# Second-layer products spread over the steps, last sums with V ahead of them, first k on a second DMA queue

### What is the reference?

```python
def stablemax3(logits):                 # s(x) = cubic series, per row, after the row's maximum is taken off
    logits = logits - jnp.max(logits, axis=-1, keepdims=True)
    s = _stablemax3_s(logits)           # x >= 0: 1 + x(1 + x/2 (1 + x/3)); else 1 / (1 - x(1 - x/2 (1 - x/3)))
    return s / jnp.sum(s, axis=-1, keepdims=True)

def _L0_attn_ref(x, w_qkv, w_out, b_out):
    qkv = (x @ w_qkv.T).reshape(B, S, 3, H, hd)
    q, k, v = jnp.transpose(qkv, (2, 0, 3, 1, 4))
    attn = stablemax3(jnp.einsum('bhsd,bhtd->bhst', q, k) * hd ** -0.5)
    out = jnp.einsum('bhst,bhtd->bhsd', attn, v)
    return jnp.transpose(out, (0, 2, 1, 3)).reshape(B, S, D) @ w_out.T + b_out

def _L0_ffn_ref(x, k0, k1, k2, s0, s1, s2):     # _conn_dense: x @ where(kernel, 1, -1)
    h = jnp.concatenate([x, -x], axis=-1)
    h = relu(s0 * _conn_dense(k0, h)) * 2       # 256 -> 512
    h = relu(s1 * _conn_dense(k1, h)) * 2       # 512 -> 512
    return s2 * _conn_dense(k2, h)              # 512 -> 128

mod = (_silu(c) @ wmod).reshape(8, 6, 1, -1)
sa, ca, ga, sb, cb, gb = (mod[:, i] for i in range(6))
ga = (2 * (ga >= 0) - 1) * jnp.maximum(jnp.abs(ga), 0.25)      # gb likewise
h = _layernorm(x) * (1 + ca) + sa
x = x + ga * _L0_attn_ref(h, w_qkv, w_out, b_out)
h = _layernorm(x) * (1 + cb) + sb
x = x + gb * _L0_ffn_ref(h, k0, k1, k2, s0, s1, s2)
```

### What was edited?

The table of the other products is written anew: place a is no longer used up to batch 7, and each step from 2 to 12 that has second-layer or y work has one chunk at c and one at d. In the steps after the last group, half of l1_2 and all of l1_3 come behind the last sums with V, and y behind x1. ACT, no longer DVE, copies V out of PSUM. In the start, the two gate products move behind k's product, and k's parts are written and the first quad's KH is read from ACT's DMA queue. QH has a semaphore of its own, which the scores wait for; the logits wait for QL and KH alone. Two of Vq's copies on POOL come a step later.

```diff
--- before.py
+++ after.py
@@ -52,41 +52,43 @@
 AHEAD = 7
 BEHIND = 2
 AV_BEHIND = 5
-LOADS = 6
+LOADS = 4
 FIRST = -1
 CHUNKS = 4
 assert CHUNKS == KC == TB
 
 
 
+
 MAIN = [
-    ("hT", 1, [(0, "a", 4)]), ("q", 1, [(0, "c", 4)]), ("k", 1, [(1, "c", 4)]),
-    ("l1_0", -2, [(3, "a", 1), (3, "c", 1), (3, "d", 1), (4, "a", 1)]),
-    ("l1_1", -2, [(4, "c", 1), (4, "d", 1), (5, "a", 1), (5, "c", 1)]),
-    ("l1_2", -2, [(6, "a", 1), (6, "c", 1), (6, "d", 1), (7, "a", 1)]),
-    ("x1", -1, [(8, "a", 4)]),
-    ("l1_3", -2, [(9, "a", 1), (9, "c", 1), (9, "d", 1), (10, "a", 1)]),
-    ("y", -2, [(10, "c", 1), (10, "d", 1), (11, "a", 1), (11, "c", 1)]),
-    ("v", 1, [(12, "c", 4)]), ("h2T", -1, [(13, "c", 4)]),
-    ("l0_0", -1, [(14, "a", 4)]), ("l0_1", -1, [(14, "c", 4)]),
-    ("l0_2", -1, [(15, "a", 4)]), ("l0_3", -1, [(15, "c", 4)]),
+    ("hT", 1, [(0, "c", 4)]), ("q", 1, [(0, "d", 4)]), ("k", 1, [(1, "d", 4)]),
+    ("l1_0", -2, [(2, "c", 1), (2, "d", 1), (3, "c", 1), (3, "d", 1)]),
+    ("l1_1", -2, [(4, "c", 1), (4, "d", 1), (5, "c", 1), (5, "d", 1)]),
+    ("l1_2", -2, [(6, "c", 1), (6, "d", 1), (7, "c", 1), (7, "d", 1)]),
+    ("x1", -1, [(8, "c", 4)]),
+    ("l1_3", -2, [(9, "c", 1), (9, "d", 1), (10, "c", 1), (10, "d", 1)]),
+    ("y", -2, [(11, "c", 1), (11, "d", 1), (12, "c", 1), (12, "d", 1)]),
+    ("v", 1, [(13, "c", 4)]), ("h2T", -1, [(13, "d", 4)]),
+    ("l0_0", -1, [(14, "c", 4)]), ("l0_1", -1, [(14, "d", 4)]),
+    ("l0_2", -1, [(15, "c", 4)]), ("l0_3", -1, [(15, "d", 4)]),
 ]
 MISC = {b: MAIN for b in range(FIRST, B - 1)}
 MISC[B - 1] = [
-    ("l1_0", -2, [(0, "a", 1), (0, "c", 1), (0, "d", 1), (1, "a", 1)]),
-    ("l1_1", -2, [(1, "c", 1), (1, "d", 1), (2, "a", 1), (2, "c", 1)]),
-    ("l1_2", -2, [(3, "a", 1), (3, "c", 1), (3, "d", 1), (4, "a", 1)]),
-    ("l1_3", -2, [(4, "c", 1), (4, "d", 1), (5, "a", 1), (5, "c", 1)]),
-    ("y", -2, [(6, "a", 1), (6, "c", 1), (6, "d", 1), (7, "a", 1)]),
-    ("x1", -1, [(8, "a", 4)]), ("h2T", -1, [(11, "c", 4)]),
-    ("l0_0", -1, [(12, "a", 4)]), ("l0_1", -1, [(12, "c", 4)]),
-    ("l0_2", -1, [(13, "a", 4)]), ("l0_3", -1, [(13, "c", 4)]),
-    ("l1_0", -1, [(14, "a", 1), (14, "c", 1), (14, "d", 1), (15, "a", 1)]),
+    ("l1_0", -2, [(0, "c", 1), (0, "d", 1), (1, "c", 1), (1, "d", 1)]),
+    ("l1_1", -2, [(2, "c", 1), (2, "d", 1), (3, "c", 1), (3, "d", 1)]),
+    ("l1_2", -2, [(4, "c", 1), (4, "d", 1), (5, "c", 1), (5, "d", 1)]),
+    ("l1_3", -2, [(6, "c", 1), (6, "d", 1), (7, "c", 1), (7, "d", 1)]),
+    ("x1", -1, [(8, "c", 4)]),
+    ("y", -2, [(9, "c", 1), (9, "d", 1), (10, "c", 1), (10, "d", 1)]),
+    ("h2T", -1, [(11, "d", 4)]),
+    ("l0_0", -1, [(12, "c", 4)]), ("l0_1", -1, [(12, "d", 4)]),
+    ("l0_2", -1, [(13, "c", 4)]), ("l0_3", -1, [(13, "d", 4)]),
+    ("l1_0", -1, [(14, "c", 1), (14, "d", 1), (15, "c", 1), (15, "d", 1)]),
 ]
+
 MISC[B] = [
-    ("l1_1", -2, [(0, "a", 2), (0, "c", 2)]), ("l1_2", -2, [(1, "a", 2), (1, "c", 2)]),
-    ("l1_3", -2, [(2, "a", 2), (2, "c", 2)]), ("y", -2, [(3, "a", 2), (3, "c", 2)]),
-    ("x1", -1, [(8, "a", 4)]), ("h2T", -1, [(11, "c", 4)]),
+    ("l1_1", -2, [(0, "c", 4)]), ("l1_2", -2, [(2, "c", 2), (4, "d", 2)]), ("l1_3", -2, [(5, "c", 4)]),
+    ("x1", -1, [(8, "a", 4)]), ("y", -2, [(8, "c", 4)]), ("h2T", -1, [(11, "c", 4)]),
     ("l0_0", -1, [(12, "a", 4)]), ("l0_1", -1, [(12, "c", 4)]),
     ("l0_2", -1, [(13, "a", 4)]), ("l0_3", -1, [(13, "c", 4)]),
     ("l1_0", -1, [(14, "a", 2), (14, "c", 2)]), ("l1_1", -1, [(15, "a", 2), (15, "c", 2)]),
@@ -97,13 +99,13 @@
 ]
 
 
-BY_DVE = ("x1", "v", "y")
+BY_DVE = ("x1", "y")
 
 
 MAIN_AT = {"xbg": 6, "wog": 5, "den_sq": 6, "den_inv": 7, "att": 7, "st2": 9, "mv2": 10, "rs2": 11, "x1n": 11,
            "w2g": 8, "st1": 6, "mv1": 7, "rs1": 9, "xn": 10}
 AT = {b: MAIN_AT for b in range(FIRST, B)}
-AT[B - 1] = MAIN_AT | {"w2g": 4, "st2": 8, "mv2": 9, "rs2": 9, "x1n": 9}
+AT[B - 1] = MAIN_AT | {"w2g": 4, "mv2": 9, "rs2": 10, "x1n": 10}
 AT[B] = MAIN_AT | {"w2g": 2, "st2": 8, "mv2": 8, "rs2": 9, "x1n": 9}
 AT[B + 1] = MAIN_AT | {"w2g": 0}
 TAIL = ("att", "x1n")
@@ -257,6 +259,7 @@
         s_rows = sem("s_rows")
         s_mrow = [sem(f"s_mrow{g}") for g in range(NQ)]
         s_qk = [sem(f"s_qk{g}") for g in range(NQ)]
+        s_qh = [sem(f"s_qh{g}") for g in range(NQ)]
         s_ot = sem("s_ot")
         s_gat = [sem(f"s_gat{g}") for g in range(2)]
         s_vq = sem("s_vq")
@@ -329,6 +332,23 @@
         block = ctx.enter_context(nc.Block())
 
 
+        def write_parts(eng, name, beta):
+            src, dst, places = (SQ, parts_q, PLACES_Q) if name == "q" else (SK, parts_k, PLACES_K)
+            for a in range(PARTS):
+                if a == 0:
+                    eng.wait_ge(s_hi, 2 * beta + "qk".index(name) + 1)
+                else:
+                    eng.wait_ge(s_taken[name], beta + 1)
+                for place in places[a]:
+                    to = dst[:, :, :, place].rearrange("g e d r s -> (g e d) r s")
+                    eng.dma_start(to, src[:, a, :].bitcast(F32)).then_inc(s_parts[name], 16)
+
+        def read_parts(eng, to, of, g, s_done):
+            for e in range(2):
+                eng.dma_start(to[ROWS * e:ROWS * e + R_PROD, 2 * g:2 * g + 2, :].bitcast(F32),
+                              of[g, e].rearrange("d c r s -> (d c) (r s)")).then_inc(s_done[g], 16)
+
+
         def pe_setup(pe):
             pe.wait_ge(s_id, 2)
             pe.wait_ge(s_silu, 3)
@@ -342,12 +362,14 @@
                 mm = nc.tensor.matmul(MB[:, 64 + n * B:64 + (n + 1) * B], wm[:, i * D:(i + 1) * D], csil,
                                  start=True, stop=True)
             mm.then_inc(s_modp, 1)
+            pe.wait_ge(s_mod, 1)
+            pe.wait_ge(s_wcp, 1)
+
+        def pe_gates(pe):
             for n, i in enumerate((2, 5)):
                 mm = nc.tensor.matmul(SA[0:B, 1, n * D:(n + 1) * D], csil, wm[:, i * D:(i + 1) * D],
                                       start=True, stop=True)
             mm.then_inc(s_gatep, 1)
-            pe.wait_ge(s_mod, 1)
-            pe.wait_ge(s_wcp, 1)
 
         def misc_product(pe, b, i, chunks):
             name, off = MISC[b][i][:2]
@@ -422,6 +444,7 @@
                     return
                 beta, g, r, tb = group(m)
                 if m % QUAD == 0 and h == 0:
+                    pe.wait_ge(s_qh[g], (beta + 1) * 2 * 16)
                     pe.wait_ge(s_mrow[g], (beta + 1) * 2 * PARTS * 16)
                 if m == 0:
                     if h == 0:
@@ -490,6 +513,8 @@
             maxima_across(m)
             logits(m + 1, 0, (0,) if alone(m + 1) else (0, 1))
             misc("d")
+            if b == FIRST and n == 1:
+                pe_gates(pe)
 
         @block.tensor
         def _(pe):
@@ -542,6 +567,10 @@
                             need(act, s_parts[name], beta * 4 * 16)
                             nc.scalar.activation(dst[:, 0, :], bank, ACT.Copy, scale=SCALE if name == "q" else 1.0)\
                                 .then_inc(s_hi, 1)
+                        elif name == "v":
+                            need(act, s_vq, NQ * beta)
+                            nc.scalar.activation(Vn[:, :, :, :].rearrange("p t h d -> p (t h d)"), bank, ACT.Copy)\
+                                .then_inc(s_taken["v"], 1)
                         elif name == "h2T":
                             need(act, s_made["l0_3"], beta)
                             nc.scalar.activation(h2T[:, :], bank, ACT.Identity, scale=mod[:, 3, beta:beta + 1],
@@ -574,6 +603,11 @@
                 nc.scalar.activation(den, den, ACT.Square).then_inc(s_dsq, 1)
             prob_of(s - BEHIND)
             take("d")
+            if b == FIRST and n == 1:
+                write_parts(nc.scalar, "k", 0)
+                act.wait_ge(s_kone, 1)
+                act.wait_ge(s_parts["k"], 4 * 16)
+                read_parts(nc.scalar, KH, parts_k, 0, s_qk)
 
         @block.scalar
         def _(act):
@@ -713,10 +747,6 @@
                         need(dve, s_x1k, beta)
                         need(dve, s_x1n, beta)
                         nc.vector.tensor_tensor(x1[:, :, :], bank4, xb[:, :, :], ALU.add).then_inc(s_taken["x1"], 1)
-                    elif name == "v":
-                        need(dve, s_vq, NQ * beta)
-                        nc.vector.tensor_copy(Vn[:, :, :, :].rearrange("p t h d -> p t (h d)"), bank4)\
-                            .then_inc(s_taken["v"], 1)
                     else:
                         need(dve, s_x1k, beta + 1)
                         need(dve, s_out, 16 * beta)
@@ -835,8 +865,8 @@
                 nc.gpsimd.tensor_scalar(x1k[:, :, :], x1[:, :, :], 1.0, 0.0, ALU.mult, ALU.add).then_inc(s_x1k, 1)
             if n in (1, 5):
                 v_in(b, 2 if n == 1 else 3)
-            if n in (13, 14):
-                v_in(b + 1, n - 13)
+            if n in (14, 15):
+                v_in(b + 1, n - 14)
             if at(s, "wog", -1, b, n):
                 pool.wait_ge(s_gA, 16 * b)
```

(26 more changed lines are left out.)

### What does the profiler show before the change?

How to read it: one execution, slowest core, us unless ns; L and a number is a source line. 1 busy time by engine, 2 the same in 40 slices (tenths; PEclk the granted TensorE clock), 3 DMA queues, 4 the chain that set the end, 5 groups by cost and what they waited for, 6 DMA issues and landing times.

```text
span 815.7 us, 9550 instructions
## 1 busy us (share of the span) xinstructions
PE 671.9 (82%) x2897; PEld 245.7 (30%) x2897; DVE 666.8 (82%) x814; ACT 589.6 (72%) x531; POOL 585.8 (72%) x348
## 2 busy tenths in 40 slices
PE   4577877777889987998889987998889989968657
PEld 2222222222223332234223422233223423412324
DVE  6789989999989899899989899889889998872020
ACT  2046778787978789787978698867878797888221
POOL 6237777789867987789768977798768977789010
PEclk9999979787999999999999999989999999989959
DMA  4532112411241042212241044103141220001100
GB/s 150 154 104 92 42 45 79 148 47 46 82 149 47 8 125 96 70 47 58 80 147 46 26 116 149 47 7 81 57 135 45 59 69 8 22 7 30 29 1 13
DMA packets 41110, 56.35 MB, mean 69 GB/s; under 512 B 7852, under 2 KB 24516, under 8 KB 41060
## 3 DMA queue, kind: packets, MB, share of 16 engines
q1 hardware_dynamic: 41060, 55.76, 22.6%
HBM read 32.06 MB, written 18.89 MB: 62 GB/s over the span
## 4 chain that ended last, share of the span: by engine, by line
PE 49%; DVE 21%; issue 16%; ACT 11%; DMA 1%; SPq 1%; POOL 0%; DVEq 0%; ACTq 0%; POOLq 0%
PE MB L395 13%; DVE mx L678 9%; PE OP L476 8%; DVE cub L667 8%; PE SA L455 7%; PE Z L435 6%; ACT prob L527 4%; PE MB L404 4%; ACT sq L516 3%; PE MB L388 2%; PE SA L395 2%; ACT hid L553 2%; PE MB L369 2%; ACT hT L538 1%; DVE x L715 1%
## 5 line engine op out<-in xcount | busy, mean ns | idle before, releaser
L814 POOL TENSOR_TENSOR cub<-cub 128x2048 f32<-128x2048 f32 x128 | 460.5, 3601 | 124.2 <-DVE cub L667 124.1
L516 ACT ACTIVATE sq<-Z,shift 128x1024 f32<-128x1024 f32 x256 | 284.3, 1113 | 155.9 <-PE Z L435 150.8
L678 DVE TENSOR_REDUCE mx<-SA 128x2 f32<-128x1024 f32 (+1 forms) x278 | 307.2, 1106 | 58.9 <-PE SA L455 57.7
L667 DVE SCALAR_TENSOR_TENSOR cub<-sq,Z 128x1024 f32<-128x1024 f32 x256 | 309.6, 1210 | 12.8 <-ACT sq L516 12.8
L527 ACT ACTIVATE prob<-cub 128x2048 f32<-128x2048 f32 x128 | 243.9, 1906 | 0.0
L455 PE MATMUL SA<-KH,QL 64*128 64x512 f32 x496 | 151.3, 543 | 59.9 <-DVE mx L678 49.1
L435 PE MATMUL Z<-QH,KH 64*128 64x512 f32 x512 | 140.5, 530 | 43.6 <-DVE cub L667 42.1
L476 PE MATMUL OP<-prob,Vq 128*16 128x512 f32 x1024 | 149.2, 657 | 0.0
L395 PE MATMUL MB<-hid,W 128*128 128x512 f32 x216 | 123.1, 658 | 1.0 <-ACT hid L553 0.6
L435 PEld LDWEIGHTS Z<-QH,KH 64*128 64x128 f32 x512 | 54.0, 201 | 207.7 <-DVE cub L667 127.4
L455 PEld LDWEIGHTS SA<-KH,QL 64*128 64x128 f32 x496 | 57.3, 203 | 192.9 <-DVE mx L678 118.4
(11 more groups left out here) (116 smaller groups left out, 391.4 us busy)
## 6 DMA issues: line engine op xcount, KB each, us to landing
parts_q<-SQ SPq DMA_DIRECT2D x32, 256.0 KB, 2.6
parts_k<-SK SPq DMA_DIRECT2D x32, 256.0 KB, 2.7
QL<-parts_q SPq DMA_DIRECT2D x64, 128.0 KB, 2.7
QH<-parts_q SPq DMA_DIRECT2D x64, 128.0 KB, 2.8
KH<-parts_k SPq DMA_DIRECT2D x64, 128.0 KB, 2.8
nd<-OT SPq DMA_DIRECT2D x128, 32.0 KB
xa<-L_attn_x SPq DMA_DIRECT2D x8, 256.0 KB, 4.1
QH<-mp SPq DMA_DIRECT2D x128, 4.0 KB
```

Source lines behind the costliest of these rows:

```text
L516: nc.scalar.activation(sq[:, h, :], Z[:, h, :], ACT.Square, bias=shift[:, 0:1]).then_inc(s_sq, 1)
L667: nc.vector.scalar_tensor_tensor(cub[:, m % RING, h, :], sq[:, h, :], CUB_ADD, Z[:, h, :], ALU.add, ALU.mult).then_inc(s_cv, 1)
L678: nc.vector.tensor_reduce(to, unit_bank(m, u)[:, heads[0]:heads[-1] + 1, :], AX_X, ALU.max)\
L814: nc.gpsimd.tensor_tensor(ff, ff, ff, ALU.mult).then_inc(s_fp, 1)
```

### What were the times without the change?

| | |
|---|---|
| median of 3 runs | 818.46 us (815.92 to 824.74) |
| profiled execution | 817.56 us, span 815.7 us |
| granted TensorE clock, mean | 0.944 of full speed |
| PE busy | 671.9 us (82%) |
| DVE busy | 666.8 us (82%) |
| ACT busy | 589.6 us (72%) |
| POOL busy | 585.8 us (72%) |
| chain that ended last, by engine | PE 49%, DVE 21%, issue 16%, ACT 11% |

### Faster or slower?

Run time went down by 3.5%.

The changed kernel takes 790.14 us (median of 4 runs, 786.48 to 794.67), the kernel before 818.63 us (4 runs, 815.92 to 824.74). The ratio is 0.9645, 95% interval 0.9568 to 0.9721: 3.5% faster. The profiled execution has a span of 784.6 us against 815.7, so 31.1 us less.

The account below looks back on a forecast made before the run. The prediction took write issues of one queue to bound the start, the slower of DVE and PE the middle, and PE's work and gaps around the last sums the end; 3 + 17 + 9 = 29 us off 818.5 gave 789.5 us, range 777 to 804.

Parts of the forecast that it names:

- the start: Stretch before the groups: k's writes on ACT's queue and gate products off the chain, gain about 3 us.
- the middle: Groups pass at the pace of the slower of DVE and PE; 16 us from evening steps, 1 from V's copy.
- the end: After the last group: earlier last sums, y's copy and perhaps a higher clock, gain about 9 us.
- evening the steps out: Middle: three-chunk steps take 5.9 us on PE, two-chunk steps 4.9, level with DVE; 16 us gained in all.
- taking V's copy off DVE: Middle: V's copy moves from DVE to ACT, which has more idle time; gain 1 us.
- the gain of a batch: Middle: 2.5 us net for each of about six and a half batches, 16 us.
- feared would fall with a busier PE: Slower case: lower clock plus chunks delaying Z and logits; middle loses 25 us, 833 us; slower by over 1%: 0.03.
- last sums 9 to 10 us earlier: End: only six chunks (5.7 us) stand ahead of the last sums with V, which come 9 to 10 us earlier.
- y's copy ahead of x1n: End: placing y's copy ahead of x1n gives about 1.5 us back.
- the clock 1 to 3 us: End: the filled gap of PE may keep the clock, low behind it before, worth 1 to 3 us.
- two products taken off the chain: Start: the two gate products, 0.95 us, leave the chain.
- about 2.5 us of issue go: Start: k's four writes issue on the ACT queue beside q's four, saving about 2.5 us of issue.

### Why was the prediction right in its sum, and where its steps were not?

The forecast was 789.5 us, 29 us less; measured were 790.14 us, and 31.1 us less in the profiled execution. The prediction priced three places: 17 us in the middle, 9 at the end, 3 at the start. They gave 23.5, 8.5 and -0.9. That two errors of 6.5 and 3.9 us largely cancel is luck.

**The middle: right place, too small.** The prediction read that a step with three second-layer chunks runs on PE alone for 5.9 us while DVE could go on after 4.9, and took 16 us for evening the steps out and 1 for taking V's copy off DVE. The middle gave 23.5 us: 27.6 from the fourth copy of hT to the last cubic, less 4.1 lost ahead of that copy. The term that was mis-sized is the gain of a batch: 2.5 us forecast, 4.1 measured (89.9 to 85.8).

The main cause of the measured gain is that DVE waits less for the logits whose maxima it takes: 35.7 us of such waits in 400 before, 18.8 after. The logits come sooner because fewer second-layer chunks pile up ahead of them in PE's queue. The timelines show PE doing its work in the order of the program, the logits have only one pair of banks, and DVE takes their maxima with just one cubic (1.2 us) in hand. A chunk of 1.05 us ahead of the logits eats that reserve; a chunk behind them is hidden under maxima and cubic. Before, chunks stood right ahead of either of a step's two logits, three in some steps; after, right ahead of one at most, and two in a step. That the place matters by itself is shown: with both chunks of a step moved behind the logits the kernel took 785.8 us, with both ahead of them 821.9 us, the same work in the same steps, and 85.3 against 91.0 us a batch where the granted clock was 1.00 in both.

How the 4.1 us part is not settled, for two reasons. The first is the clock, which the prediction feared would fall with a busier PE. It went the other way. From 220 to 620 us the mean granted clock was 0.97 before and, rounded, 1.00 after. Before, it fell from the higher to the lower of its two levels (2.4 and 1.2 GHz) six times in that stretch, after only once; the fall at 270 us before came behind a wait of PE for a cubic of 1.0 us, and the two passes of a chunk then took 2.07 us and not 1.05. In the batches with a granted clock of 1.00 the gain is 2.2 us (87.8, one batch, to 85.6), which is close to the forecast; the other 1.9 go with the clock. That is one batch of one trace for the kernel before. What makes it fall was not tried.

The second is that evenness and place were not parted cleanly. With two chunks in every such step, but one of them still at place a between Z and the logits, the period was 88.7 us, 1.0 less than with the old table and the same V copy (89.7) and 2.9 more than in the changed kernel. In its one batch with the clock at 1.00 that kernel took 86.1 us, only 0.5 more than the changed one and 1.7 less than the kernel before. And with only the old second-layer and y places put back, all else new, the period was 93.6 us, 3.7 more than before. So even counts, places and clock act together, and neither of the first two can be called the smaller part.

On this the Trainium skill (Perfetto Trace Analysis, Optimization Strategy) advises to find the gaps on the most-contended engine and what each waits for. This case's trace agrees that it leads to the cause: the gaps of DVE, 84% busy, are those waits for PE's logits. The share of PE, 83%, would not have told the two apart.

**V's copy on ACT: wrong reason.** The prediction gave it 1 us, for DVE's load. With the copy back on DVE the kernel took 806.4 us, 16 more. With the old table, the copy's engine is worth 0.2 us a batch; with the new one 2.7. The new table has h2T right behind v in one bank, and DVE's copy comes a step later: PE then stood still for 2.0 us in every batch. The copy by ACT is what makes the new table pay, not a relief for DVE.

**The end: right, its parts nearly so.** Forecast 9 us, measured 8.5; with the old order of the end put back the end took 68.9 us again in place of 60.0. The steps: last sums 9 to 10 us earlier forecast, 8.4 measured (22.1 to 13.7 us behind the last cubic); y's copy ahead of x1n 1.5 forecast, 1.3 measured (from the start of x1's product to that of x1n 5.53, then 6.85 us); the clock 1 to 3 us forecast, 1.7 measured. The passes behind x1n show the clock: the four transposes of h2T took 1.10 us and now 0.64, the two l0 products behind the first 3.41 us and now 2.43, the last one 1.11 and now 0.87. (From x1n to the second layer's first pass it is 2.1 us less, 11.5 and then 9.4; the other 0.4 us lie in x1n itself, on DVE.) The first l0 product still runs at the lower clock, 2.04 us. PE was idle for 2.7 us ahead of x1, and not 7.3, and for 2.2 ahead of h2T, and not 5.5; the mean granted clock there is 0.81 (746 to 755 us) against 0.55 (770 to 785). The Trainium skill (TensorE: Matmul & The Clock Gate, What's actually happening) has a clock that is throttled by default and released by activity, with two levels; by that rule, a filled gap keeps it up, and this trace agrees.

**The start: wrong.** Forecast were 3 us, for issues of k's writes beside q's on a second queue and for two products taken off the chain. Measured: nothing, the first cubic came 0.9 us later. The step that failed is "about 2.5 us of issue go": the last write was issued 1.3 us earlier, and its landing took 3.86 us and not 2.98, the read behind it 3.73 and not 3.25, so that it ended 0.2 us later than before. From 17 to 23 us the 16 DMA engines were full in both kernels (share 1.02 to 1.04, 340 to 380 GB/s), so the traces say that the bytes set the end of this stretch and not the issues; k put back on the first queue by itself was not run. The product of k, too, stood on the chain now, 1.56 us behind that of q. The rest of the 0.9 us comes with the new table: with the old one, and the same start, the reads landed as late (26.67 us), but the first cubic came at 46.0 us, 0.5 earlier than before, where the changed kernel has V's product (2.00 us at 38.93) on its chain. The Trainium skill (DMA: Bandwidth & Descriptors, Issuing engines are not separate DMA queues) says that DMAs of several issuing engines run on the same 16 engines and that only the time of initiating is saved. This trace agrees.

### What carries over to other kernels?

In a queue that works in order, extra work goes behind what the bottleneck engine waits for next, not ahead of it: with two chunks a step, behind or ahead was 5.7 us a batch at the same granted clock. Before a gain is put down to the order, compare stretches of equal granted clock: here that takes the gain of a batch from 4.1 to 2.2 us. Who empties a shared bank, and when in the step, belongs to the schedule: a copy moved to another engine can be worth nothing with one table and 16 us with the next. Before a second DMA queue is taken for a stretch, look at its DMA share: where that is near 1, as here, earlier issues may only make the landings longer.

### What did the runs show that was not expected?

**The batch ahead of the second layer went the other way.** From the third to the fourth hT copy, where no second-layer work runs, the time was 85.1 us before and 88.6 after; with both chunks at d 90.0, with both at c 91.0, with the old table and V by ACT 82.7. The mean granted clock from 120 to 220 us was 0.85, 0.81, 0.75, 0.69 and 0.86: those with the lower clock were slower. The clock is not all: with V copied by DVE this batch took 91.4 us at 0.80, with the old second-layer places 87.6 at 0.74. With the old order of the end, where the work up to here is just that of the changed kernel, it took 90.0 us at 0.75, so 1.4 us lie between two traces of the same table. All products of that batch stand at c and d in the new table, and all eight traces with them there took 86.5 to 91.4 us, the two with the old places 82.7 and 85.1; but why the clock is lower there was not tried, and how much of the 3.5 us is the clock stays open.

**The granted clock of the first 75 us is no reading in every trace.** From 25 to 75 us it is 1.00 in the trace of before and 0.50 after, while the first two passes of logits took 0.79 and 0.80 us. They ran at the same rate, the lower level, since later in both traces two such passes take 0.43. So the means over the whole span, 0.944 before and 0.915 after, cannot be compared.
